# Delta rounds: decay rows, scans and inverse roots of the next round placed in the tail of the round before

### What does this kernel compute?

```python
beta = jax.nn.sigmoid(b)
g = -jnp.exp(A_log) * jax.nn.softplus(a + dt_bias)
q = _l2norm(q)                      # x * rsqrt(sum(x * x) + eps)
k = _l2norm(k)
...
G = jnp.cumsum(gc, -1)
diff = G[..., :, None] - G[..., None, :]
M = jnp.where(strict, bc[..., :, None] * jnp.exp(diff) * jnp.einsum('nbhtd,nbhsd->nbhts', kc, kc), 0.0)
A = jnp.where(incl, scale * jnp.exp(diff) * jnp.einsum('nbhtd,nbhsd->nbhts', qc, kc), 0.0)
Tinv = solve_triangular(I + M, I, lower=True)
u0 = Tinv @ (bc * vc);  w = Tinv @ (bc * exp(G) * kc)
...
S = exp(gC) * S + kd^T @ u          # over the chunks
xg = o * jax.nn.silu(z)
xg = xg * jax.lax.rsqrt(jnp.mean(xg * xg, -1, keepdims=True) + 1e-06) * norm_weight
return xg.reshape(B, T, -1) @ W_out
```

### What does the change do?

The decay rows `a`, their scans `e`, and the inverse roots of the norms of round e+1 are made in the tail of round e; for round 0 they are made ahead of its front. The row sums `sr`, column sums `ss` and decay rows count on a semaphore of their own (`dn_ahead_pe`), the scans on `dn_ahead_dve`, the roots on `dn_ahead_pool`. Column sums come right behind `z 2`. The rows of round e+1 are loaded once the decay rows of round e are done.

```diff
-    FRONT = [("a", g) for g in range(4)] + [("k",)] + ...
+    FRONT = [("pad", -2), ("pad", -1), ("k",)] + ...
-    TAIL += [("sr",), ("z", 2), ("z", 3)] + [("xt", 0, h) for h in range(GR)] + [("ss",), ("out", 0)]
+    TAIL += [("sr",), ("a", 0), ("a", 1), ("z", 2), ("ss",), ("a", 2), ("a", 3), ("z", 3)]
+    TAIL += [("xt", 0, h) for h in range(GR)] + [("out", 0)]
-    PROJ = PJ + ZJ + [("sr",), ("ss",)]
+    SUMS = [("sr",), ("a", 0), ("a", 1), ("ss",), ("a", 2), ("a", 3)]
+    PROJ = PJ + ZJ + SUMS
+    SCANS = [("e", 0), ("e", 1), "ss", ("e", 2), ("e", 3)]
+    ROOTS = ["r", "nk", "rq", "r2", "c2"]
...
@@ SyncE, in the loop over rounds
-                    sp.wait_ge(pm.sem, pm.after(e - 1, ("a", 3)))
-                    for n in range(3):
-                        sp.dma_start(rows[n:n + 1, :], first_gates.parts[...]).then_inc(s_rows, 16)
+                    if first(e):
+                        load_rows(e)
+                    if not last_round(e):
+                        sp.wait_ge(sm.sem, sm.after(e, ("a", 3)))
+                        load_rows(e + 1)
                     if last_round(e):
...
                     else:
                         sp.wait_ge(pj.sem, pj.after(e, PJ[-1]))
                         sp.dma_start(w[:], d["dn_w"][e + 1]).then_inc(s_w, 16)
@@ TensorE
+                def decay_rows(e, groups):
+                    pe.wait_ge(s_rows, 48 * (e + 1))
+                    for g in groups:
+                        bank = take(("a", g), e, e - 1)
+                        nc.tensor.matmul(m.bank[:, bank, :], ones3[:], rows[:, J * P * g:J * P * g + J * P],
+                                         start=True, stop=True).then_inc(sm.sem, 1)
@@ TensorE, front: the loop over ("a", g) is gone; tail:
                         sum_rows(e + 1)
+                        decay_rows(e + 1, range(2))
                     ahead(("z", 2))
+                    if not last_round(e):
+                        sum_columns(e + 1)
+                        decay_rows(e + 1, range(2, 4))
                     ahead(("z", 3))
...
                     turned(0, lambda h, j: xn[:, 2 * h, j, :], "xn")
-                    if not last_round(e):
-                        sum_columns(e + 1)
@@ ScalarE
                 def sums(e):
-                    act.wait_ge(pj.sem, pj.after(e, ("sr",)))
+                    act.wait_ge(sm.sem, sm.after(e, ("sr",)))
@@ GpSimd: the roots leave front() and come behind the last xg of the tail
                         t.tensor_tensor(xg[:, h, 1::C, :], os_[:, h], z[s][:, 1::C, h, :], ALU.mult).then_inc(gm.sem, 1)
+                    if not last_round(e):
+                        inverse_roots(e + 1)
                     for h in range(GR):
                         root(1, h)
@@ VectorE: the scans leave front(); tail:
-                    ahead(20, 21, 22, 23)
...
+                        scans(e + 1, range(2))
                         square_sums(e + 1)
+                        ahead(20, 21)
+                        scans(e + 1, range(2, 4))
+                        ahead(22, 23)
```

More of the change, by code:

```diff
@@ L406, in delta_rounds @@
     NCH = len(CH)
-    FRONT = [("a", g) for g in range(4)] + [("k",)] + [("qk", c) for c in range(C)] + [("kk", c) for c in range(C)]
+    FRONT = [("pad", -2), ("pad", -1), ("k",)] + [("qk", c) for c in range(C)] + [("kk", c) for c in range(C)]
     def two(*name):
@@ L434, in delta_rounds @@
     AHEAD = [("sq", a) for a in range(2)] + [("sr",)]
-    V = [("e", g) for g in range(4)] + [("kd", h) for h in range(GR)]
+    SCANS = [("e", 0), ("e", 1), "ss", ("e", 2), ("e", 3)]
+    V = [("kd", h) for h in range(GR)]
     V += [("a", h, c) for c in range(C) for h in range(GR)]
@@ L451, in delta_rounds @@
     A += [(n, c, h) for n, c in (("sq", 0), ("xt", 0), ("xt", 1), ("sq", 1)) for h in range(GR)]
-    G = ["r", "nk", "rq", "r2", "c2"]
-    G += [("ec", g) for g in range(4)] + [("xi", c) for c in range(C)]
+    ROOTS = ["r", "nk", "rq", "r2", "c2"]
+    G = [("ec", g) for g in range(4)] + [("xi", c) for c in range(C)]
     G += [("r", h) for h in range(GR)]
@@ L457, in delta_rounds @@
     MAT = [j for j in RING if j not in PROJ and j[0] != "pad"]
-    pj, vj, aj = (Count(m.sem(f"dn_proj_{n}"), s) for n, s in (("pe", PROJ), ("dve", V_PROJ), ("act", A_PROJ)))
+    pj, vj, aj = (Count(m.sem(f"dn_proj_{n}"), s) for n, s in (("pe", PJ + ZJ), ("dve", V_PROJ), ("act", A_PROJ)))
     pm, vm, am, gm = (Count(m.sem(f"dn_mat_{n}"), s) for n, s in (("pe", MAT), ("dve", V), ("act", A), ("pool", G)))
     zj = Count(m.sem("dn_gate_act"), ZJ)
-    norms = Count(m.sem("dn_ahead_dve"), ["ss"])
+    sm = Count(m.sem("dn_ahead_pe"), SUMS)
+    norms = Count(m.sem("dn_ahead_dve"), SCANS)
+    roots = Count(m.sem("dn_ahead_pool"), ROOTS)
     gh = Count(m.sem("dn_ahead_act"), AHEAD)
@@ L478, in reader @@
         n = job[0]
[L479 to L482, removed]
         if n == "k":
@@ L590, in _, with load_rows @@
                     sp.dma_start(dst[:], d["dn_" + src]).then_inc(s_cst, 16)
+                def load_rows(e):
+                    for n in range(3):
+                        sp.dma_start(rows[n:n + 1, :], first_gates.parts[4 * J * e:4 * J * e + 4 * J, n, :]).then_inc(s_rows, 16)
                 for e in range(ROUNDS):
@@ L600, in _ @@
                         sp.dma_start(wz[:], d["dn_wz"][e]).then_inc(s_wz, 16)
-                    sp.wait_ge(pm.sem, pm.after(e - 1, ("a", 3)))
-                    for n in range(3):
-                        sp.dma_start(rows[n:n + 1, :], first_gates.parts[4 * J * e:4 * J * e + 4 * J, n, :]).then_inc(s_rows, 16)
+                    if first(e):
[3 more added lines that the diff above has]
+                        load_rows(e + 1)
                     if last_round(e):
@@ L622, in _ @@
                 pe.sem_inc(pm.sem, pm.credit())
+                pe.sem_inc(sm.sem, sm.credit())
                 first_gates.tensor_logits(pe)
@@ L636, in take @@
                             k, r = k + len(RING), r - 1
+                    if r < 0:
+                        for had in SUMS[1:]:
+                            if bank_of(had) == n % 8:
+                                pe.wait_ge(norms.sem, norms.after(0, "ss" if had == ("ss",) else ("e", had[1])))
                     if last_round(r) and RING[k] in FOLDS:
@@ L645, in take @@
                             pe.wait_ge(gh.sem, gh.after(r + 1, ("sr",)))
+                        elif RING[k][0] == "a":
+                            pe.wait_ge(norms.sem, norms.after(r + 1, ("e", RING[k][1])))
                         else:
@@ L674, in gates_ahead @@
                     sum_rows(e)
+                    decay_rows(e, range(2))
                     sum_columns(e)
+                    decay_rows(e, range(2, 4))
+                def decay_rows(e, groups):
[4 more added lines that the diff above has]
+                                         start=True, stop=True).then_inc(sm.sem, 1)
                 def sum_rows(e):
@@ L682, in sum_rows @@
                                                 sq[:, i // 2, BANK * (i % 2):BANK * (i % 2) + BANK], start=True, stop=True)
-                    last.then_inc(pj.sem, 1)
+                    last.then_inc(sm.sem, 1)
                 def sum_columns(e):
@@ L715, in front @@
                     q, k = ct[s][:, 0], ct[s][:, 1]
[L717 to L723, removed]
                     pe.wait_ge(sj.sem, sj.after(e, ("silu", 1)))
@@ L1008, in scaled_gates @@
                     def scaled_gates(tiles):
-                        act.wait_ge(gm.sem, gm.after(e, "rq"))
+                        act.wait_ge(roots.sem, roots.after(e, "rq"))
                         act.wait_ge(zj.sem, zj.after(e, ZJ[-1]))
@@ L1087, in front @@
                 def front(e, s):
-                    act.wait_ge(gm.sem, gm.after(e, "nk"))
+                    act.wait_ge(roots.sem, roots.after(e, "nk"))
                     for g, (h, c) in enumerate(GS):
@@ L1108, in _, with inverse_roots @@
                 pool.sem_inc(gm.sem, gm.credit())
+                pool.sem_inc(roots.sem, roots.credit())
                 pool.wait_ge(s_cst, 32)
-                def front(e, s):
[L1112 to L1121, removed]
+                def inverse_roots(e):
+                    pool.wait_ge(norms.sem, norms.after(e, "ss"))
+                    t.tensor_tensor(rr[:], ssv[:], m.neghalf[:].rearrange("p (a t) -> p a t", a=2), ALU.pow).then_inc(roots.sem, 1)
+                    pool.wait_ge(roots.sem, roots.after(e, "r"))
+                    t.tensor_tensor(nk[:], ssv[:, 1], rr[:, 1], ALU.mult).then_inc(roots.sem, 1)
+                    t.tensor_scalar(rq[:], rr[:, 0], float(HW) ** -0.5, None, ALU.mult).then_inc(roots.sem, 1)
+                    t.tensor_tensor(r2[:], rr[:, 1], rr[:, 1], ALU.mult).then_inc(roots.sem, 1)
+                    pool.wait_ge(roots.sem, roots.after(e, "r2"))
+                    t.tensor_tensor(c2[:], gates[:, e, 0], r2[:].unsqueeze(2).to_broadcast([P, NT, GR]),
```

(30 more changed lines are left out.)

### What did one profiled run look like?

One profiled execution on the slowest core, in us unless ns is written; L12 is line 12 of the kernel. 1 busy time (PEld: TensorE's weight loads), 2 busy tenths in 40 slices (PEclk: granted clock), 3 DMA queues, 4 the chain that ended last, 5 costly groups with the idle time before them and its releaser, 6 DMA issues. The chain is left out here.

```text
span 762.9 us, 16561 instructions; the slowest of 8 cores (747.1 to 762.9 us)
## 1 busy us (share of the span) xinstructions
PE 670.9 (88%) x6804; PEld 511.8 (67%) x6804; DVE 436.5 (57%) x935; ACT 338.5 (44%) x779; POOL 186.4 (24%) x189
## 2 busy tenths in 40 slices
PE   2968988898898888899998679999999997878998
PEld 2747776677776777678796355565656696645675
DVE  1678776877968768644354476666566235452111
ACT  2845742347335542422322366666566313452221
POOL 1013004510343005521223033333323101331121
PEclk9999999999999989968879699999999998799999
DMA  6060020303011020814400720000000089001700
GB/s 208 17 214 2 22 93 1 114 2 114 1 48 67 3 85 1 259 35 130 114 1 1 302 71 1 1 1 1 1 1 1 1 286 397 4 1 48 263 0 8
DMA packets 11163, 55.71 MB, mean 73 GB/s; under 512 B 2576, under 2 KB 4240, under 8 KB 6864
## 3 DMA queue, kind: packets, MB, share of 16 engines
q1 hardware_dynamic: 10944, 54.39, 20.8%
q10 hardware_dynamic: 144, 0.26, 0.1%
HBM read 54.46 MB, written 0.13 MB: 72 GB/s over the span
## 5 line engine op out<-in xcount | busy, mean ns | idle before, releaser
L1169 DVE SCALAR_TENSOR_TENSOR dn_ct<-dn_raw,dn_cw,dn_ct 128x256 f32<-128x256 f32 x192 | 88.4, 526 | 1.9 <-ACT dn_ct L988 1.7
L1652 POOL TENSOR_SCALAR mla_prob<-mla_prob,mla_rec 128x1601 f32<-128x1601 f32 x32 | 51.4, 1605 | 120.5 <-DVE mla_rec L1724 120.5
L709 PE MATMUL bank<-xnT,dn_w 128*128 128x256 f32 x256 | 64.6, 405 | 7.4 <-DMA dn_w<-in_dn_w 4.5
L1700 DVE TENSOR_REDUCE mla_nh<-bank 128x1 f32<-128x800 f32 x64 | 60.5, 986 | 11.4 <-PE bank L1582 11.2
L709 PEld LDWEIGHTS bank<-xnT,dn_w 128*128 128x128 f32 x256 | 49.9, 202 | 16.2 <-DMA dn_w<-in_dn_w 4.7
L1582 PE MATMUL bank<-mla_rot,mla_q 64*128 64x400 f32 (+1 forms) x256 | 56.4, 548 | 2.4 <-DVE mla_q L1570 1.6
L1676 ACT ACTIVATE mla_prob<-bank,mla_nm 128x800 f32<-128x800 f32 x32 | 29.8, 930 | 56.7 <-DVE mla_nm L1703 56.7
L1616 PE MATMUL bank<-mla_PT,mla_kv 128*64 128x256 f32 (+1 forms) x416 | 51.1, 386 | 2.0 <-ACT mla_cT L1664 2.0
L1598 PE MATMUL bank<-ident,mla_prob 128*128 128x128 f32 x384 | 48.0, 273 | 2.2 <-DVE mla_PT L1713 2.2
L1133 POOL TENSOR_TENSOR dn_R<-dn_vp,dn_ks 128x512 f32<-128x512 f32 x8 | 10.0, 1267 | 152.6 <-DVE dn_ks L1270 152.6
L1616 PEld LDWEIGHTS bank<-mla_PT,mla_kv 128*64 128x64 f32 (+1 forms) x416 | 28.4, 136 | 27.4 <-issue 11.6
(11 more groups left out here) (278 smaller groups left out, 1403.1 us busy)
## 6 DMA issues: line engine op xcount, KB each, us to landing
moe_ring<-in_m_w SPq DMA_DIRECT2D x16, 1152.0 KB, 15.0
dn_w<-in_dn_w SPq DMA_DIRECT2D x4, 2048.0 KB, 10.2
dn_wz<-in_dn_wz SPq DMA_DIRECT2D x4, 1024.0 KB, 8.1
dn_wo<-in_dn_wo SPq DMA_DIRECT2D x4, 1024.0 KB, 7.8
fold_square<-in_mla_square SPq DMA_DIRECT2D x4, 768.0 KB, 5.2
fold_wide<-in_mla_wide SPq DMA_DIRECT2D x4, 640.0 KB, 4.2
fold_low<-in_mla_low SPq DMA_DIRECT2D x1, 1536.0 KB, 7.2
ffn_gate<-in_f_gate SPq DMA_DIRECT2D x1, 1024.0 KB, 6.1
```

The costliest lines, as they stand in the source:

```text
L709: last = nc.tensor.matmul(m.bank[:, bank, SEQ * a:SEQ * a + SEQ], w[:, k, 2 * hf + a, HW * ch:HW * ch + HW], m.xnT[:, k, :], start=(k == 0 ...
L1169: t.scalar_tensor_tensor(out=ct[s][:, ch, j], in0=raw[:, ch, j, i:i + SEQ], scalar=cw[s][:, j, ch, i:i + 1], in1=ct[s][:, ch, j], op0=ALU. ...
L1652: self.nc.gpsimd.tensor_scalar(self.prob[:, u % 2, :], self.prob[:, u % 2, :], self.rec[:, u % 2:u % 2 + 1], 1.0, ALU.mult, ALU.mult).then ...
L1700: nc.vector.tensor_reduce(self.nh[:, u % 2, half:half + 1], m.bank[:, 2 * half:2 * half + 2, 0:width], mybir.AxisListType.XY, ALU.max, neg ...
```

### How fast was the old version?

| | us |
|---|---|
| median of 3 runs | 766.98 |
| the profiled execution | 764.65 |
| its span on the slowest core | 762.9 |
| TensorE matmul busy | 670.9 (88%) |
| VectorE busy | 436.5 (57%) |
| ScalarE busy | 338.5 (44%) |
| GpSimd busy | 186.4 (24%) |
| delta rounds, about | 29 to 345 |

### What happened to the run time?

The kernel now needs 1.3% less time.

The changed kernel takes 755.72 us (median of 4 runs, 754.98 to 758.8), the kernel before, beside it, 766.8 us. The ratio is 0.9867 (95% interval 0.9836 to 0.9897): 1.3% faster, some 10 us. In some executions the cores of one die are granted a lower clock in a stretch behind the rounds (0.81 from 529 to 688 us in one trace); times and ratios here are from executions without it and, where none is without it, from the cores of the other die.

The account below looks back on a forecast made before the run. TensorE's program was taken to bound the delta rounds, with one chain through VectorE's scans holding it at each round start. Terms: -8.2 + 4.8 = -3.4, taken as -2.9 us, giving 764.1 us, range 760.5 to 769.

Parts of the forecast that it names:

- moving the scans: Round starts: four scans (4.55 us) leave the VectorE chain that TensorE's first projection waits for; -8.2 us together.
- holding back the weight loads of rounds 2 and 3: SyncE in later rounds: the wait for decay rows ends in the tail before, with some 7 us to spare; no cost.
- the late weights of round 1: Round 0's front: weights leave near 55.6, not 35.72, land near 65.8; the projection begins 4.8 us later.
- each start: Start of a delta round: first turns come near 241.9 instead of 244.47, so 2.6 us less.
- The tail: End of each round: takes in decay products on TensorE and scans in VectorE's idle slots; 0.8 us longer.
- start of the projection: TensorE's first projection in a round's front: starts near 232.3 instead of 235.62.
- The start of round 3: Last round's start, with shorter fold jobs there: given a gain of 3 us.
- slack that will not hold: Tails: some of their slack will not hold, so the sum of -3.4 us is taken as -2.9.

### Why was the prediction wrong?

It gave 764.1 us with a range down to 760.5; the time was 755.7. It had the direction and the main mechanism right. What failed is the size of two gains: moving the scans was put at 8.2 us and was worth some 13 to 15, and holding back the weight loads of rounds 2 and 3 was put at nothing and was worth some 5 us in the old kernel. The cost it named, the late weights of round 1, was put at 4.8 us and was some 7.

**The main cause of the gain** is what the prediction put first. The four scans (4.6 us on VectorE a round) stood between the last head and kd (the products of k with the decay), and TensorE's next projection waited for what came of them. With scans and roots in the tail, and every weight load at its old time, the kernel ran at 0.9808 of the time before (0.9737 to 0.9879; 750.6 and 749.2 us): 14.7 us less, 13.0 in the mean of the cores. With the roots alone in the tail it took 765.3 and 763.3 us, where the old kernel took 763.8; with the scans and decay rows in the tail, the roots in the front and the weights of round 1 at their old time it ran at 0.9777 (0.9744 to 0.9811), with fronts of 15.5 us and not 18.6. So it is the scans, with the decay rows they read.

**One step that failed: the later loads.** SyncE now waits for the decay rows of the next round before it loads the weights of rounds 2 and 3. The prediction saw this wait and put it down as harmless, "with some 7 us to spare". It is a gain. The old kernel with nothing changed but these two loads moved from the levels into the tail ran at 0.9935 (0.9902 to 0.9969), 5 us less. In the levels they coincided with stops of TensorE of 1.1 to 2.4 us for which the profile names no releaser but issue, at fixed places of the program, and on some cores half-clock stretches followed. The stops were there in the old trace, in the waits of single cores; the prediction asked only whether each load arrives in time, not what it disturbs while it runs.

**The other, and the larger: each start was worth more than 2.6 us.** Where the clock held, the fronts of rounds 1 and 2 went from 18.6 to 15.6 us, 3.05 each. The tail was forecast rightly: 0.87 us more on TensorE (0.8 was forecast), made good by the 1.03 us of decay products that left the front. So a start gave 3.2 us. The forecast's own start of the projection, 232.3 and not 235.62, is 3.3 us earlier; it then put the first turns 9.6 us behind that start, where the old trace has 8.85 (235.62 to 244.47), and lost 0.7 us a start without a reason. The changed kernel has 8.85 too. The start of round 3, put at 3 us, gave 4.4 us in the front, in the mean of the cores.

On top, in the old kernel four of the sixteen fronts of rounds 1 and 2 took 20.3 us. In them the projection ran 5.38 us and not 3.69, right behind four waits of 0.46 to 0.63 us: two for scans, one for kd, one for AT. Here core 5 of the kernel before, first the timeline, then the view of stretches (length, busy time and instructions of PE, PEld, DVE, ACT and POOL, granted clock, DMA share, GB/s):

```profile
236.85 0.66 PE L747 MATMUL bank<-ident,dn_ct 128*128 128x128 f32 x4 [0.46 <-DVE dn_E L1197]
237.96 0.66 PE L747 MATMUL bank<-ident,dn_ct 128*128 128x128 f32 x4 [0.46 <-DVE dn_E L1197]
239.14 0.66 PE L747 MATMUL bank<-ident,dn_ct 128*128 128x128 f32 x4 [0.52 <-DVE dn_kd L1203]
240.43 5.38 PE L709 MATMUL bank<-xnT,dn_w 128*128 128x256 f32 x16 [0.63 <-DVE dn_AT L1209]
```

```profile
232.00:239.00 7.00, 5.61 (x39) 4.21 (x37) 6.76 (x9) 2.51 (x10) 4.71 (x7) 1.00 0.67 273
239.00:246.00 7.00, 6.23 (x24) 5.08 (x25) 4.87 (x9) 2.64 (x10) 0.03 (x1) 0.76 0.00 0
```

The granted clock falls from 1.00 to 0.76 in the stretch behind these waits, so about half of it is at 1.2 GHz. In the kernel with only the roots moved, scans still in the front, seven of sixteen such fronts took 20.3 us; in the five kernels with the scans in the tail none of eighty was above 15.6 us. So the drop goes with the scans in the front. That it is their waits that cause it was not tested alone. The Trainium skill, "TensorE: Matmul & The Clock Gate", section "A second HAM failure mode: psum-queue depth-cycling", tells of a kernel whose frequent short idles between groups of matmuls throw the clock back to half; this trace agrees in kind. In the mean over all cores the three fronts got 11.3 us shorter and the tails before them 0.3 to 0.7 each, where the forecast had 8.2 for both.

**The third, against the forecast: the late weights of round 1.** It had 4.8 us; the front of round 0 grew by 6.4 us in the mean of the cores (20.1 to 23.4 us against 15.4 to 16.2). As it also began 1.3 us sooner, its first turns came 5.1 us later, close to the forecast. The load left at 55.4 us as forecast (55.6); it landed faster than the 10.2 us assumed on core 3, which waited 3.7 us, but other cores waited up to 6.7 us, and behind the wait the first products ran partly at half clock (5.36 us for 3.69). With this load back at its old time the front is 15.7 us on every core. In the time of the kernel it cost more: 0.9867 against 0.9777 is some 7 us, and with this load alone put back the cores' spans were 7.7 us shorter in the mean.

The sum by measured shares: 0.9808 for the scans and roots moved, times 0.9935 for the later loads, is 0.9744; with both, and round 1's weights at their old time, the kernel measured 0.9757 and, with the roots in front, 0.9777. The late first load takes it back to 0.9867. In us, -14.7 - 5 + 7 is some -13, where about -10 was measured; the interval of the first term alone is 5 us to either side, so the terms are not known better than that. Forecast were -8.2 + 4.8, cut to -2.9 us for "slack that will not hold", which had no row behind it.

What stays open is what holds the instructions back. The stops over 1 us in rounds 0 and 1 stand in the three kernels that have the loads in the levels (14 of 24 cores at the place in round 0) and in none of the others. Each ended 1.1 to 1.7 us after an instruction packet had come in, and these packets came late beside a load: 5.7 to 6.7 us after the one before, and 4.5 to 5.7 without a load. That they queue behind the load's packets was not seen itself. The Trainium skill, "DMA: Bandwidth & Descriptors", section "Queues, rings and completion order", says that each DMA engine takes turns between its queues one whole packet at a time, by which an instruction packet would wait its turn behind one of the load; packets of this load took 0.6 to 0.7 us in the mean, so a delay of about 1 us is in line with it.

### What carries over to other kernels?

When work is moved ahead, look at what the new waits do to the in-order queue of loads: here one wait moved three loads, lost some 7 us with one and, as measured in the old kernel, won about 5 with the other two. Ask of every large load not only whether it arrives in time but what TensorE does meanwhile; here the levels, with hundreds of small matmuls a round, bore a load badly and the tails bore it well. And with several cores the metric is the slowest, so what strikes single cores can count for more than its mean (4.6 against 2.3 us when the two later loads were moved).

### What did the runs show of the hardware?

- TensorE stopped at the same place of its program in round 0's fifth level, with issue as the only releaser named: 0.26 to 0.83 us with no weight load under way (one core of 40 did not stop), 0.54 to 1.9 us with 2 MB arriving. All stops over 0.25 us in the rounds ended 1.1 to 1.7 us after the end of an instruction packet. A similar stop of up to 2.6 us stands at about 263 to 283 us in every kernel here, on some of its cores, while a 1.5 MB load (fold_low) is under way or has just landed, with and without the change.
- Four waits of about half a microsecond between short transposes were followed on some cores by a drop to half clock (5.38 us for a job of 3.69), on others not; with the scans moved, and one such wait left, in 16 of 16 fronts of the changed kernel it did not come.
- A wait of 3.6 to 6.7 us for the late weights came with a half-clock stretch on every core, and the job behind it took 5.3 to 6.5 us for 3.69.
